# Causal attention: batch 0's norm in the first stage, seven PSUM banks for the first projections, input transposed one step earlier, mixture's norm per batch

**Profile.** How to read it: one execution, slowest core, us unless ns; L and a number is a source line. 1 busy time by engine, 2 the same in 40 slices (tenths; PEclk the granted TensorE clock), 3 DMA queues, 4 the chain that set the end, 5 groups by cost and what they waited for, 6 DMA issues and landing times. The chain is left out here.

```text
span 1429.2 us, 22649 instructions
## 1 busy us (share of the span) xinstructions
PE 1277.6 (89%) x8184; PEld 1022.5 (72%) x8184; DVE 714.3 (50%) x1562; ACT 659.1 (46%) x1667; POOL 522.0 (37%) x499
## 2 busy tenths in 40 slices
PE   4679993689999999968999999988999997999997
PEld 3556661457766667647888888877989986778885
DVE  4356655454655645436333333385555555733335
ACT  2646661245545545543344343355555552343432
POOL 1320003344434434323455555313222231355544
PEclk8979996999999999997999999999999997999999
DMA  6011101000000000014111111000000001243422
GB/s 225 1 38 33 32 20 45 1 1 2 1 1 1 2 1 1 2 55 138 45 44 44 44 46 42 1 20 1 1 1 2 1 1 56 81 122 104 120 83 89
DMA packets 43326, 55.21 MB, mean 39 GB/s; under 512 B 6592, under 2 KB 36032, under 8 KB 42976
## 3 DMA queue, kind: packets, MB, share of 16 engines
q1 hardware_dynamic: 43232, 53.97, 12.6%
HBM read 48.58 MB, written 1.18 MB: 35 GB/s over the span
## 5 line engine op out<-in xcount | busy, mean ns | idle before, releaser
L103 PE MATMUL ps<-c_hT,c_w_parts 128*128 128x512 f32 x768 | 182.5, 394 | 0.6 <-DVEq L1366 0.6
L103 PEld LDWEIGHTS ps<-c_hT,c_w_parts 128*128 128x128 f32 x768 | 144.0, 190 | 29.4 <-issue 0.7
L103 PE MATMUL ps<-e_hT,e_up 128*128 128x512 f32 x576 | 140.8, 397 | 0.1
L1774 POOL TENSOR_TENSOR d_prob<-d_prob,d_inv 128x512 f32<-128x512 f32 x64 | 66.7, 1042 | 174.4 <-DVE d_inv L1736 174.1
L1422 POOL TENSOR_TENSOR c_act<-c_hidden,c_act 128x512 fp32r<-128x512 f32 x64 | 81.6, 1297 | 132.1 <-ACT c_act L1323 132.1
L103 PEld LDWEIGHTS ps<-e_hT,e_up 128*128 128x128 f32 x576 | 109.7, 191 | 25.2 <-DVE e_hidden L2013 0.6
L1160 POOL TENSOR_TENSOR b_prob<-b_prob,b_inv 128x256 f32<-128x256 f32 (+1 forms) x128 | 103.2, 827 | 58.3 <-DVE b_inv L1037 58.3
L672 DVE TENSOR_REDUCE a_nmax<-ps 128x2 fp32r<-128x512 f32 x128 | 81.9, 686 | 59.7 <-PE ps L558 59.4
L1107 ACT ACTIVATE b_prob<-ps,b_nmax 128x128 f32<-128x128 f32 (+1 forms) x256 | 105.3, 423 | 12.5 <-DVE b_nmax L1042 11.5
L1096 ACT ACTIVATE b_probT<-ps 128x512 f32<-128x512 f32 x64 | 38.2, 598 | 156.3 <-PE ps L918 156.3
L1660 ACT ACTIVATE d_prob<-ps,d_nmax 128x256 f32<-128x256 f32 x128 | 59.6, 471 | 95.8 <-DVE d_nmax L1732 95.8
(11 more groups left out here) (322 smaller groups left out, 2901.6 us busy)
## 6 DMA issues: line engine op xcount, KB each, us to landing
c_w<-in_L_ffn_w SPq DMA_DIRECT2D x48, 256.0 KB, 3.2
e_raw<-in_e_blocks SPq DMA_DIRECT2D x24, 384.0 KB, 3.3
e_spread<-e_weights SPq DMA_DIRECT2D x16, 384.0 KB, 4.3
a_kz<-a_kT SPq DMA_DIRECT2D x128, 32.0 KB, 1.8
e_spread<-e_weights SPq DMA_DIRECT2D x16, 256.0 KB, 4.2
wq<-in_L_ffn_wq SPq DMA_DIRECT2D x1, 2048.0 KB, 11.9
wo<-in_L_ffn_wo SPq DMA_DIRECT2D x1, 2048.0 KB, 17.3
wq<-in_L_xattn_Wq SPq DMA_DIRECT2D x1, 2048.0 KB, 11.3
```

The costliest lines, as they stand in the source:

```text
L103: mm = pe.matmul(out, lhsT[a], rhs[b], start=start and n == 0, stop=stop and n == len(terms) - 1)
L1774: pool.tensor_tensor(p, p, inv[:, u, :].unsqueeze(2).to_broadcast([P, GQ, SEQ]), ALU.mult).then_inc(s_prob, 1)
```

**Old kernel.**

| what | before |
| --- | --- |
| median of 3 runs | 1437.51 us |
| lowest to highest | 1431.13 to 1439.19 us |
| profiled execution, its own time | 1430.94 us |
| span of the profile | 1429.2 us |
| PE busy (TensorE matmul) | 1277.6 us, 89% |
| PEld busy (TensorE weight load) | 1022.5 us, 72% |
| DVE busy (VectorE) | 714.3 us, 50% |
| ACT busy (ScalarE) | 659.1 us, 46% |
| POOL busy (GpSimd) | 522.0 us, 37% |

**Reference program.**

```python
def layernorm(x):  # eps 1e-5
    return (x - mean(x)) / sqrt(var(x) + eps)

def rms(x, w):
    return x * rsqrt(mean(x * x) + eps) * w

x = x + rope_cross_attention(layernorm(x), ctx)          # 32 heads of 8
h0 = layernorm(x)                                        # input of the layer below
h = rms(h0, ln_w)
q, k = rope((h @ wq), (h @ wk)); v = h @ wv              # 32 query heads, 8 key heads of 64
scores = where(causal, q @ k.T / sqrt(64), -1e30)
h1 = h0 + (softmax(scores) @ v) @ wo
h = rms(h1, ff_ln_w)
weights = softmax(top_k(h @ wg, 4))                      # 16 experts
x = x + h1 + sum_e weights[e] * ((silu(h @ w1[e]) * (h @ w3[e])) @ w2[e])
x = x + masked_cross_attention(layernorm(x), ctx)        # 16 heads of 128
x = x + mixture_top8(layernorm(x))                       # 32 experts
```

**Patch.**

- The LayerNorm of batch 0 and the statistics of its RMSNorm are made inside the first attention, at three steps after batch 0's rows are final. The result is kept in spare rows of x; the causal attention only multiplies it by the RMSNorm's factor, and ScalarE instead of VectorE copies it to h0.
- The first eight projections go to banks 5, 0, 1, 2, 3, 4, 5 and 7 instead of all to bank 5. The first four rotations use two sets of product buffers in turn (the second lies in prob).
- AT_HT goes from -17 to -18. The projections k and v wait for hT alone (a new semaphore s_hT, ahead of hT_parts), no longer for hT_parts and its rest.
- GpSimd rounds the four chunks of wq after the RMSNorm's statistics and result of batch 0 have been taken, and no longer around them.
- The RMSNorm of the mixture is made in place in h0: batches 0 to 2 inside the causal attention, 46 and 50 steps after their first scores, and batch 3 at the mixture's start.
- The gate weights of the last mixture are loaded later, into a place that the layers before it no longer use.

```diff
@@ -512,6 +513,14 @@
+        def first_x(i):
+            return m.x[:, i, :]
+        def first_h0(i):
+            return m.x[:, TILES + i, :]
...
@@ -676,6 +685,14 @@
                             finish(b)
+                    if finishing(s, 18) == 0:
+                        dve.wait_ge(s_x, 1)
+                        layernorm_variance(dve, m.b_ln, first_x, 0)
+                    if finishing(s, 22) == 0:
+                        layernorm_result(dve, m.b_ln, first_x, first_h0, 0)
+                    if finishing(s, 26) == 0:
+                        dve.wait_ge(m.b_ln.done, TPB)
+                        rmsnorm_square(dve, m.b_rms, first_h0, 0)
...
@@ -717,6 +734,9 @@
                 for b in range(BATCH):
+                    if b == BATCH - 1:
+                        gpsimd_rstd(pool, m.b_ln, m, 0)
+                        gpsimd_rstd(pool, m.b_rms, m, 0)
...
@@ -746,8 +766,11 @@
-    AT_HT, AT_K, AT_KT, AT_V = -17, (-16, -14), (-9, -7), (-8, -6)
+    AT_HT, AT_K, AT_KT, AT_V = -18, (-16, -14), (-9, -7), (-8, -6)
     FIRST, END = AT_HT, UNITS + AT_ADD
+    AT_NEXT = (AT_ADD + 34, AT_ADD + 38)
+    START_BANKS = (5, 0, 1, 2, 3, 4, 5, 7)
+    START_ROPES = 4
...
@@ -817,16 +840,30 @@
-        (s_zero, s_wq, s_wq_rest, s_side_ps, s_side, s_side_rest, s_proj, s_rope_mul, s_v, s_r, s_score, s_nmax, s_exp,
+        (s_zero, s_wq, s_wq_rest, s_hT, s_h0_first, s_side_ps, s_side, s_side_rest, s_proj, s_rope_mul, s_v, s_r, s_score, s_nmax, s_exp,
...
-                "zero", "wq", "wq_rest", "side_ps", "side", "side_rest", "proj", "rope_mul", "v", "r", "score", "nmax", "exp",
+                "zero", "wq", "wq_rest", "hT", "h0_first", "side_ps", "side", "side_rest", "proj", "rope_mul", "v", "r", "score", "nmax", "exp",
...
+        def normal(b):
+            return m.x[:, TILES:, :] if b == 0 else hn[:, :, :]
+        def projected(at):
+            return ps[:, START_BANKS[at] if at < len(START_BANKS) else PROJ, :]
+        def products_of(r):
+            if r < START_ROPES and r % 2:
+                return prob[:, 4:6, :, :].rearrange("p s a n -> p s (a n)")
+            return mul[:, :, :]
...
@@ -854,11 +891,14 @@
                     b, c = (n, 0) if what != "q" else divmod(n, CHUNKS)
-                    pe.wait_ge(s_side_rest, side("h", b, 0))
+                    if what == "q":
+                        pe.wait_ge(s_side_rest, side("h", b, 0))
+                    else:
+                        pe.wait_ge(s_hT, b + 1)
                     if what == "q" and b == 0:
                         pe.wait_ge(s_wq_rest, c + 1)
-                    if at:
-                        last = projections[at - 1]
+                    if at == 6 or at >= len(START_BANKS):
+                        last = projections[0 if at == 6 else 6 if at == len(START_BANKS) else at - 1]
...
@@ -866,10 +906,10 @@
                         if what == "q":
-                            mm = split_matmul(pe, ps[:, PROJ, :], [hT_parts[:, r, k, of_tile] for r in range(2)],
+                            mm = split_matmul(pe, projected(at), [hT_parts[:, r, k, of_tile] for r in range(2)],
                                               [wq[:, c, r, k, :] for r in range(2)], k == 0, k == KD - 1)
                         else:
-                            mm = pe.matmul(ps[:, PROJ, :], hT[:, k, of_tile], {"k": m.wk, "v": m.wv}[what][:, k, :],
+                            mm = pe.matmul(projected(at), hT[:, k, of_tile], {"k": m.wk, "v": m.wv}[what][:, k, :],
...
@@ -913,6 +953,8 @@
                         pe.wait_ge(s_probT_late if i else s_probT, j)
+                    elif u == 1:
+                        pe.wait_ge(s_v, 1)
...
@@ -986,19 +1028,20 @@
-                    rmsnorm_result(dve, rms, lambda i: hn[:, i, :], lambda i: hr[:, i, :], b)
-                    dve.tensor_copy(h0[:, b * TPB:(b + 1) * TPB, :], hn[:, :, :]).then_inc(s_h0, 1)
+                    rmsnorm_result(dve, rms, lambda i: normal(b)[:, i, :], lambda i: hr[:, i, :], b)
+                    if b:
+                        dve.tensor_copy(h0[:, b * TPB:(b + 1) * TPB, :], hn[:, :, :]).then_inc(s_h0, 1)
...
-                    if r:
-                        dve.wait_ge(s_r, r)
-                    src = ps[:, PROJ, :].rearrange("p (h d) -> p h d", d=B_HD)
+                    if r >= 2:
+                        dve.wait_ge(s_r, r if r > START_ROPES else r - 1)
+                    src = projected(projections.index((what, n, i))).rearrange("p (h d) -> p h d", d=B_HD)
...
-                    by_cos, by_sin = (mul[:, a, :].rearrange("p (h d) -> p h d", d=B_HD) for a in range(2))
+                    by_cos, by_sin = (products_of(r)[:, a, :].rearrange("p (h d) -> p h d", d=B_HD) for a in range(2))
...
@@ -1008,7 +1051,10 @@
-                    dve.wait_ge(s_h0, b + 1)
+                    if b:
+                        dve.wait_ge(s_h0, b)
+                    else:
+                        dve.wait_ge(s_h0_first, 1)
...
@@ -1028,8 +1074,7 @@
-                for part in (h0_variance, h0_result, h0_square, h0_normalised):
-                    part(0)
+                h0_normalised(0)
...
@@ -1060,6 +1105,12 @@
                             part(b)
+                    b = batch_at(s, AT_NEXT[0])
+                    if b is not None:
+                        rmsnorm_square(dve, m.c_rms, row(h0, b), b)
+                    b = batch_at(s, AT_NEXT[1])
+                    if b is not None:
+                        rmsnorm_result(dve, m.c_rms, row(h0, b), row(h0, b), b)
...
@@ -1070,7 +1121,9 @@
                         for k in range(KD):
-                            act.activation(hT[:, k, :], ps[:, SIDE, k * SEQ:(k + 1) * SEQ], ACT.Copy, scale=m.ln_w[:, k:k + 1])
+                            last = act.activation(hT[:, k, :], ps[:, SIDE, k * SEQ:(k + 1) * SEQ], ACT.Copy, scale=m.ln_w[:, k:k + 1])
+                        last.then_inc(s_hT, 1)
+                        for k in range(KD):
...
@@ -1085,6 +1138,7 @@
+                act.activation(h0[:, 0:TPB, :], normal(0), ACT.Copy).then_inc(s_h0_first, 1)
...
@@ -1121,7 +1175,7 @@
-                        act.activation(v[:, b % 2, i, :], ps[:, PROJ, :], ACT.Copy).then_inc(s_v, 1)
+                        act.activation(v[:, b % 2, i, :], projected(projections.index(p)), ACT.Copy).then_inc(s_v, 1)
...
@@ -1138,7 +1192,8 @@
-                    pool.tensor_tensor(out, mul[:, 0, :], mul[:, 1, :], ALU.add).then_inc(s_r, 1)
+                    by_cos, by_sin = (products_of(r)[:, a, :] for a in range(2))
+                    pool.tensor_tensor(out, by_cos, by_sin, ALU.add).then_inc(s_r, 1)
...
@@ -1146,10 +1201,8 @@
-                gpsimd_rstd(pool, ln, m, 0)
-                split_rest(0)
-                gpsimd_rstd(pool, rms, m, 0)
-                for c in range(1, CHUNKS):
+                pool.wait_ge(rms.done, TPB)
+                for c in range(CHUNKS):
...
@@ -1165,6 +1218,9 @@
                             gpsimd_rstd(pool, n, m, b)
+                    b = batch_at(s, AT_NEXT[0])
+                    if b is not None:
+                        gpsimd_rstd(pool, m.c_rms, m, b)
...
@@ -1208,8 +1264,8 @@
-        rms = Norm(t, "c_rms", TILES, rms=True)
-        h = t.sb("c_h", [P, TILES, DIM])
+        rms = m.c_rms
+        h = m.inner
...
@@ -1337,7 +1393,8 @@
-                vector_rmsnorm(dve, rms, lambda i: m.inner[:, i, :], lambda i: h[:, i, :], 0)
+                last = TILES - TPB
+                vector_rmsnorm(dve, rms, lambda i: h[:, last + i, :], lambda i: h[:, last + i, :], BATCH - 1)
...
@@ -1408,7 +1465,7 @@
-                gpsimd_rstd(pool, rms, m, 0)
+                gpsimd_rstd(pool, rms, m, BATCH - 1)
...
@@ -1516,6 +1573,7 @@
+                sp.wait_ge(s_w_rest, D_KV + FOLDS)
...
@@ -2159,6 +2215,7 @@
+        m.b_ln, m.b_rms = Norm(m, "b_ln", TPB), Norm(m, "b_rms", TPB, rms=True)
...
@@ -2174,10 +2231,13 @@
+            m.c_rms = Norm(w, "c_rms", TPB, rms=True)
...
+        m.e_gate = m.sb("e_gate", [P, KD, E_EXPERTS])
+        m.e_alpha = m.sb("e_alpha", [P, 1])
...
```

More of the change, by code:

```diff
@@ L220, in __init__ @@
         self.st = t.sb(name + "_st", [P, tiles, 6])
+        small = t.sb(name + "_small", [P, 9, tiles])
         self.mean2, self.diff, self.dev, self.mean, self.diff2, self.half, self.mean_sq, self.ve, self.r = (
-            t.sb(f"{name}_{s}", [P, tiles]) for s in ("mean2", "diff", "dev", "mean", "diff2", "half", "mean_sq", "ve", "r"))
+            small[:, i, :] for i in range(9))
         self.steps = tiles + 6 + 2 * rms
@@ L802, in causal_attention @@
         t = Memory(nc, stack)
-        ln, rms = Norm(t, "b_ln", TPB), Norm(t, "b_rms", TPB, rms=True)
+        ln, rms = m.b_ln, m.b_rms
         h0 = m.inner
@@ L2149, in build @@
         m.ln_w, m.ff_ln_w = (m.sb(n, [P, KD]) for n in ("ln_w", "ff_ln_w"))
-        m.e_gate = m.sb("e_gate", [P, KD, E_EXPERTS])
-        m.e_alpha = m.sb("e_alpha", [P, 1])
         m.s_d_weights, m.s_e_gate = m.sem("d_weights_in"), m.sem("e_gate_in")
```

**Effect.** Change in run time: -2.4%.

The kernel after takes 1401.84 us (median, 1398.74 to 1403.57) against 1435.8 us of the kernel before (median of four executions, the three above and one more). The ratio is 0.976 with a 95% interval of 0.973 to 0.980: 2.4% faster, some 34 us. The profiled execution after took 1402.98 us with a span of 1401.2 us. The profiled execution before was one of its shorter ones, so the two spans differ by 28.0 us, and the table accounts for those.

What follows compares the result with a forecast made beforehand. The prediction took TensorE (89% busy) to bound the kernel, with the change acting where it stands idle. Its terms, -17 - 10 - 6 + 3 = -30 us, led from 1437.5 to 1407 us, range 1397 to 1418.

Steps and rivals of the forecast that it cites:

- the start of the mixture: Mixture's start: six of eight norm statistics (2.0 us) and results (3.9 us) leave the path, saving 6 us.
- the extra norm work: Both attentions: VectorE gets about 3 us of norm work per batch, mostly hidden in its waits; 3 us lost in all.
- The start of the causal attention: Causal attention's start: norm already made, projections not waiting for one bank; first scores at 250 instead of 267.12, saving 17 us.
- The input one step earlier: Later batches' k projections: earlier transpose and shorter wait remove nearly all of 9.0 us waiting and slow matmuls, saving 10 us.
- strongest way to the other side: Added VectorE blocks delay row maxima and TensorE some 3 us in each of a dozen places: 1445 us; slower given 0.01.

**Why the kernel became faster, and where the prediction was right or wrong.**

**The main cause** is that TensorE no longer stands idle at the causal attention's start. The first scores came 41.85 us after the stage's begin and now come 23.34 us after it: 18.5 us of the 28.0 by which the profiled spans differ. TensorE's own work in that stretch is the same (18.90 us busy before, 18.98 after), so its idle time fell from 23.0 to 4.4 us. The next 9.0 lie in the attention behind the first scores, and 1.7 at the mixture's start. The prediction had put the kernel at 1407 us, 30 below before; it took 1401.84, within the range given, with the largest parts where they had been put. One of its terms missed, the start of the mixture, and one came out partly by luck, the extra norm work.

**The start of the causal attention, forecast 17 us, measured 18.5: right.** It had said that the transpose of the normed input would no longer wait for two norms and that the projections would no longer wait for one bank. TensorE's wait ahead of the transpose fell from 14.3 to 2.08 us. Each half was tested alone. With the norm back at the stage's begin, the first scores came 32.15 us after it; with all projections in one bank again, 32.33 us. So each half is worth about 9 us, and neither makes the result alone. It had also said that GpSimd's rounding of wq would decide when the first rotated k is added. That is what the timeline shows: the four chunks end at 239.0 us, 11.4 us after the begin, and the sum of k starts there, 1.05 us after VectorE's last product. But the first scores did not hang on that sum, as the forecast took it: TensorE went on with q and was busy 17.89 of the 18.13 us from the first k to the first scores. What is left there is its own work, some 2.8 us of it the granted clock, which was 0.50 during both k projections (6.74 us for eight matmuls, where four took 1.96 us at 1.00).

The long wait before had a second source that the change took away with the norm. The two short multiplications by the RMSNorm's factor took 4.77 us beside GpSimd's chunks and take 0.58 us alone, now that GpSimd starts behind them. No run separates this from the norm's own part. The Trainium skill, "SBUF — State Buffer", section "SBUF: two separate sides", says that VectorE, where it runs in a mode with two ports or reads two inputs in SBUF, shares a pair of ports with GpSimd as an exclusive lock, so that the one that comes second stands still for the whole instruction of the other. The rows agree with that, 0.29 us for one multiplication alone against 2.4 us, which is the length of one chunk of GpSimd (7.04/3 = 2.35).

**The input one step earlier, forecast 10 us, measured 9 to 12: right in kind and size.** With the step put back alone, the stretch behind the first scores grew by 9.4 us, as TensorE again waited 2.1 us in the mean for hT in each of three batches and ran slower behind two of the waits. The other half of that edit, k waiting for hT instead of the rest of hT_parts, does nothing for these batches once the step is earlier (no wait at any of them when undone); it gives 0.9 to 1.3 us at the stage's start. In the kernel before, k waited 3.0 us at the later step; with the new semaphore and that step it waits 2.1 in the mean. Both halves together are worth 11.9 us: in the kernel without the mixture's norm per batch, this stretch took 356.60 us, against 368.50 in the kernel before. The net 9.0 is this less what the extra norm work cost.

**The extra norm work on VectorE, forecast 3 us, measured 2.9 in the causal attention: the size right, partly by luck.** With the mixture's norm put back at the mixture's start, the attention became 2.9 us shorter. VectorE's own added work there is 196.27 - 187.90 = 8.4 us in three batches. The parts of the first two batches cost nothing: 309 us behind the first scores, the kernels with and without them are within 0.1 us of each other. Where the third batch's statistics stand ahead of a row maximum, the exponentials come late and TensorE waits 1.69 us for them instead of 0.39. Behind that wait the granted clock fell, and 17 matmuls took 3.70 us instead of 2.10. The wait came in every kernel with this norm, the fall of the clock in three of six, so the cost is 1.3 us, or 2.9 where the clock falls. The forecast had named the added work, but no clock. Its strongest way to the other side, a delay of some 3 us in each of a dozen places, did not come: there was one place.

**The start of the mixture, forecast 6 us, measured 1.7: wrong.** The term counted 6 us of VectorE work that leaves the path. The first matmul of the router's logits comes 7.84 us after the stage's begin instead of 12.53, 4.7 us sooner and not 6. The forecast took six eighths of the eight multiplications' 5.20 us, as if all were equally long, but the first three of them ran beside GpSimd's chunks, at 1.3 us each in the kernel before:

```profile
641.47 3.89 DVE L277 TENSOR_SCALAR c_h<-inner,c_rms_r 128x256 f32<-128x256 f32 x3 [1.76 <-POOL c_rms_r L289]
```

The other five took some 0.34 us each. The two that are left still run beside the chunks and take 2.62 us, so 2.6 us went and not 3.9. The larger step that failed is the tacit one, that everything behind the norm keeps its length. The logits went from 4.6 to 7.6 us, because they ran at a granted clock of 0.50 (1.2 GHz) instead of 0.87 in the mean. In the kernel before, TensorE went from the last transposes into the logits without a break, having worked on for some 4 us. In the kernel after it works for 2.30 us, stands idle for 3.22 us until the last batch is normed, works for 1.1, stands for 1.15, and reaches the logits at 0.50. With those two gaps filled by transposes that nothing uses, the logits took 5.2 us, most of them at 0.99. The Trainium skill, "TensorE: Matmul & The Clock Gate", section "Part 1: The HAM clock gate", says that the slow clock is the default state and that activity releases it. At which clock the logits begin agrees with that in the three kernels; that the clock fell again within the filled kernel's logits, with no idle time ahead of it, is not explained by any run.

So the per-batch norm of the mixture gained 1.8 us at the mixture's start and cost 2.9 us within the attention in these two profiles. Without it the kernel took 1400.22 us and with it 1401.84; the two intervals overlap, so this part of the change gave nothing that can be measured.

**What stays open.** The first attention ended 2.3 us later in the profiled execution after than in that before. At a mean granted clock of 0.92 the two kernels without the early norm reached this point at 224.97 and 225.27 us and the five with it between 225.59 and 227.57; a sixth with it came at 224.13, at 0.94. So the early norm probably costs something there, but one execution of each kernel does not size it. The stretch from the first expert matmul to the end, 1.1 us shorter, ran from 771.8 to 776.2 us in the other kernels, so nothing is shown there; what the gate weights' later load does was not tested, nor was ScalarE's copy to h0. The medians differ by 34 us and the spans by 28.0; that is because the profiled execution before was 4.9 us below its kernel's median and the one after 1.1 us above, and which stages those 6 us lie in is not known.

**What to carry to other kernels.**

Work that several engines must do in turn before the first matmul of a stage belongs into the stage before, as soon as its input is final; and with it should go whatever shares a resource with it, here GpSimd's large subtractions beside VectorE's short ones. Where a stage starts up, use every bank that is still free, so that TensorE's matmuls, their evacuation and the sum behind them overlap. Before counting saved norm work as saved time, look at what TensorE does in the shortened stretch: a gain that opens a gap ahead of short matmuls can be given back in their clock, and work moved ahead of a chain such as row maximum and exponential is not always free even where its engine is busy only half the time: of three such places here two cost nothing and one 1.3 us, or 2.9 with the clock. A row that merges several instructions is no measure of one of them where another engine ran beside only some.

**What the runs showed of the hardware.**

- The clock can stay at 0.50 through 7.6 us in which TensorE is busy 6.98 us with the router's logits. With the gaps ahead of them filled, it was 0.99 for 2.8 us and then fell to 0.50 in the middle of the same matmuls, without a wait.
- The clock also rises at different points for the same work. The second k projection, 1.54 us of idle time ahead of it, took 3.75 us at a granted clock of 0.51 in the kernel with one bank and 1.96 us at 1.00 in the kernel before:

```profile
247.13 1.96 PE L872 MATMUL ps<-wk,b_hT 128*128 128x512 f32 x4 [1.54 <-DVE b_mul L1005]
```

- A VectorE multiplication of 128x256 in float32 took 2.4 us beside GpSimd's chunks of 2.35 us, 1.3 us beside its chunks of 1.27 us, and some 0.3 us with GpSimd idle.
